# Three unread matmuls behind each tile's sums, and forty ahead of them, in the second layer of a sparse two-layer graph network

## The chip, the cores and the metric

The kernel runs on one core of one Trainium2 chip. The metric is device time in microseconds (us) of one execution, as the median of several runs. The engines of the core are named as the profile names them: PE is TensorE's matmul path and PEld its weight loads, DVE is VectorE, ACT is ScalarE, POOL is GpSimd, and SP is the engine that issues most of the transfers (DMAs).

## The reference, cut to what matters

`x` is 8192 x 128, `adj` is 8192 x 8192 in fp32 (a dense array in which about one entry in 4096 and the whole diagonal are not zero).

```python
# layer 1
r  = x + 0.9 * (adj @ x) + 0.1 * h
x1 = layernorm(r)
# layer 2
pos = (adj > 0); neg = (adj < 0)
node = concat([pos @ x1, neg @ x1]) @ node_weight + node_bias
edge = (adj @ x1) @ edge_weight + edge_bias
out  = layernorm(x1 + relu(node) + edge)
```

## The kernel before

The 8192 rows are worked in 64 tiles of 128 rows, on one core, each engine with an instruction stream of its own; semaphores alone set the order between engines. Nothing is scheduled by a tool: the order in each stream is that of the code.

**Layer 1** reads the whole matrix (268 MB) once, one tile of 4.2 MB at a time. ACT turns a quarter tile into signs in bf16 (L558), PE folds the signs into packed words with bf16 matmuls (L385, 128 x 256 columns each, 32 a tile), and PE, DVE and POOL make from these words a list of the places of the nonzero entries (some tiny bf16 matmuls at L394 to L396 and L409). POOL then fetches by indirect DMA the values (L333) and the rows of `x` (L344), and PE sums them with fp32 matmuls of 128 columns (L424 and L426: three for the listed entries, the third of 64 rows only, and one for the diagonal). DVE normalises.

**Layer 2** (from L446 in the code of PE) doesn't read the matrix again; it uses the lists of layer 1. When the last rows of `x1` have been stored, POOL fetches for each tile three blocks of rows of `x1` (L359, three indirect DMAs a tile, into a ring of eight buffers). PE does for tile t `sums_of(t)`, and then `projections(t - 1)`. `sums_of` is three fp32 matmuls at L460 (128 x 256 columns; the third has 64 rows) and one at L462, all into one bank; `projections` is four fp32 matmuls of 128 columns (L470 to L473), of which two add a bias and have one row only. In the profile each fp32 matmul is two records. ACT copies the sums out of PSUM (L608), makes the picks of the diagonal for tile t + 1 (L601), and later does the ReLU (L615) and the square root (L620). DVE makes the selection matrices ("picks") for a coming tile (L801, L803), two tiles behind the sums that free their buffer, and does the rest of the normalisation (L811 to L836). SP stores the result four tiles at a time (L261). Picks, sums, projections and their copies all have two buffers.

Between the layers PE does one matmul for a check of the lists (L448), waits for the weights of layer 2 (L450), which were issued some 40 us earlier, and then waits at the first `sums_of` for the first three fetched blocks.

Banks of PSUM: layer 2 uses banks 2 to 5, the check uses bank 0; bank 1 held words in layer 1 and is read by nobody in layer 2. `bit_of` (bf16, 128 x 16 x 128) and `ident_b` (bf16 identity) are constants, made at the start of the program.

Of the kernel before, what the change touches and what calls it, by code (L numbers as in the profile page):

```python
# [5 lines left out]
def two_layer_graph_kernel(nc, x, adj, h, wn, bn, we, be, out, x1_rows):  # L6
# [56 lines left out]
    with ctx:  # L63
        def sb(name, shape, dt=fp32):
            return ctx.enter_context(nc.sbuf_tensor(name, shape, dt))
# [7 lines left out]
        def sem(name):  # L73
            return ctx.enter_context(nc.semaphore(name))
# [4 lines left out]
        ident_b = sb("ident_b", [P, P], bf16)  # L79
# [5 lines left out]
        bit_of = sb("bit_of", [P, BITS, P], bf16)  # L85
# [62 lines left out]
        bank = [ctx.enter_context(nc.psum_tensor(f"bank{i}", [P, 512], fp32)) for i in range(8)]  # L148
# [4 lines left out]
        sums2 = bank[2:4]  # L153
        proj2 = bank[4:6]
        judged = bank[0]

        wait_carrier = sem("wait_carrier")
        const_ready = sem("const_ready")
# [32 lines left out]
        def need(eng, s, value):  # L191
            if value > 0:
                eng.wait_ge(s, value)
# [171 lines left out]
        def _(pe):  # L365
# [83 lines left out]
                .then_inc(totals_ready, 1)  # L449
            pe.wait_ge(weights_landed, 64)  # L450

            def sums_of(t):
                i, s = t % 2, t % RING2
                need(pe, gathered2[s], (t // RING2 + 1) * (16 * BLOCKS))
                need(pe, x1_tile_ready, t + 1)
                need(pe, pick2_ready, t + 1)
                need(pe, sumsT2_ready, t - 1)
                for b in range(BLOCKS):
                    n = LAST if b == BLOCKS - 1 else P
                    nc.tensor.matmul(sums2[i][:, 0:2 * P], G2[s][0:n, b, :], pick[i][0:n, b, :, :],  # L460
                                     start=(b == 0), stop=False)
                nc.tensor.matmul(sums2[i][:, 0:2 * P], X1[:, t, :], pick[i][:, BLOCKS, :, :],  # L462
                                 start=False, stop=True).then_inc(sums2_ready, 1)

            def projections(t):
                i = t % 2
                need(pe, sumsT2_ready, t + 1)
                need(pe, var2_ready, t - 1)
                node, edge_out = proj2[i][:, 0:F], proj2[i][:, F:2 * F]
                nc.tensor.matmul(node, sumsT2[i][:, 0, :], Wn[:, 0, :], start=True, stop=False)  # L470
                nc.tensor.matmul(node, ones[0:1, :], bn_row, start=False, stop=True)  # L471
                nc.tensor.matmul(edge_out, sumsT2[i][:, 1, :], We, start=True, stop=False)  # L472
                nc.tensor.matmul(edge_out, ones[0:1, :], be_row, start=False, stop=True)\  # L473
                    .then_inc(proj2_ready, 1)

            for t in range(TILES + 1):
                if t < TILES:
                    sums_of(t)
                if t == 1:
                    pe.wait_ge(bad_ready, 1)  # L480
                    nc.tensor.matmul(judged[:, 0:1], ones[:, :], bad_any[:, :], start=True, stop=True)\
                        .then_inc(judged_ready, 1)
                if t >= 1:
                    projections(t - 1)
# [4 lines left out]
            with pe.If(general > 0):  # L489
                pe.wait_ge(g_blocks_landed, 32)  # L490
                pe.wait_ge(zero_ready, 1)
                for l in (1, 2):
# [25 lines left out]
                    with pe.Fori(0, TILES) as t:  # L518
# [6 lines left out]
                        with pe.Fori(0, TURNS) as u:  # L525
                            turn = t * TURNS + u
                            n = turn * SLOTS
# [453 lines left out]
```

## Time and profile before

| | us |
|---|---|
| median of 3 runs (1195.54 to 1197.55) | 1196.2 |
| the profiled execution's own time | 1195.74 |
| its span, from the first to the last instruction | 1193.9 |
| PE busy | 1031.1 (86%) |
| ACT busy | 647.8 (54%) |
| POOL busy | 584.8 (49%) |
| DVE busy | 551.2 (46%) |

The span has two parts. To about 710 us the matrix is read, at some 415 GB/s. From 746 us to 1188 us layer 2 runs. The page's second part cuts the span into 40 slices of 29.85 us; the row PEclk in it is TensorE's granted clock in tenths of its full 2.4 GHz, so 5 is 1.2 GHz. A timeline row gives the start, the busy time and the number of records merged into it; the time between the starts of two rows of one engine is what the work of the first has taken, since the busy time of the last record also holds its way through the array.

### The profile page before, as it was taken

Reading aid. Unit: us, or ns where it says so; the run is one execution under the profiler, and the core shown is the slowest. Engines: PE = TensorE matmul, PEld = TensorE weight load, DVE = VectorE, ACT = ScalarE, POOL = GpSimd, SP = SyncE. Lnnn points to the kernel's source line nnn. Section 1 sums busy time; section 2 is a strip of 40 time slices with the busy share of each in tenths; the row PEclk is TensorE's granted clock in tenths of the full one; section 3 lists DMA queues with packets and bytes.
Section 4 is the critical chain, followed back from the end, with each engine's and each line's share of the span. In section 5 each row is a group of like instructions: output and inputs, shape, how many; then the busy total and the mean of one; then the engine's idle time right before and its main releaser. Section 6 shows DMA issues by size and latency. Waiting matters only on the chain.

```text
span 1193.9 us, 19879 instructions
## 1 busy us (share of the span) xinstructions
PE 1031.1 (86%) x6787; PEld 691.4 (58%) x6787; DVE 551.2 (46%) x2868; ACT 647.8 (54%) x834; POOL 584.8 (49%) x603
## 2 busy tenths in 40 slices
PE   3887878878788988878878873999999999999998
PEld 2555556656555655555555652666666666666665
DVE  4455545545545555545555455233343343343342
ACT  5878878878878778778778860122222122122121
POOL 4655555555545545545545553774444444444400
PEclk9878878777878678788678675555555555555555
DMA  9999999999999999999999950111111111111100
GB/s 392 418 414 415 414 416 415 416 417 415 413 418 412 414 418 413 413 416 414 414 415 414 406 205 32 35 42 28 27 27 31 27 32 36 27 27 31 27 9 19
DMA packets 61578, 303.65 MB, mean 254 GB/s; under 512 B 18772, under 2 KB 19498, under 8 KB 28708
## 3 DMA queue, kind: packets, MB, share of 16 engines
q1 hardware_dynamic: 43044, 285.43, 58.0%
q0 software_dynamic: 18432, 16.93, 5.4%
q8 instruction: 56, 0.92, 0.3%
q14 instruction: 46, 0.38, 0.1%
HBM read 298.08 MB, written 8.39 MB: 257 GB/s over the span
## 4 chain that ended last, share of the span: by engine, by line
PE 44%; DMA 42%; ACT 5%; DVE 4%; issue 3%; POOL 1%; SPq 0%; POOLq 0%; ACTq 0%
DMA adj<-in_adj 38%; PE bank L460 17%; PE bank L462 6%; ACT signs L558 5%; DMA vals<-in_adj,at 4%; PE bank L472 4%; PE bank L473 4%; PE bank L471 4%; PE bank L385 3%; PE bank L470 2%; PE bank L424 2%; PE bank L409 1%; DVE bit_of L663 1%; DVE pick L748 1%; PE bank L426 1%
## 5 line engine op out<-in xcount | busy, mean ns | idle before, releaser
L558 ACT ACTIVATE signs<-adj 128x2048 bf16<-128x2048 f32 x256 | 487.4, 1907 | 122.7 <-DMA adj<-in_adj 118.7
L385 PE MATMUL bank<-signs,bit_of 128*128 128x256 bf16 x2048 | 361.6, 340 | 74.9 <-ACT signs L558 74.4
L333 POOL DMA_INDIRECT vals<-in_adj,at x192 | 188.7, 983 | 279.5 <-DVE at L741 222.4
L385 PEld LDWEIGHTS bank<-signs,bit_of 128*128 128x128 bf16 x2048 | 231.1, 120 | 161.2 <-ACT signs L558 100.2
L359 POOL DMA_INDIRECT signs<-x_rows,col x192 | 192.5, 1003 | 207.7 <-PE bank L462 150.9
L344 POOL DMA_INDIRECT gathered<-in_x,col x192 | 189.2, 985 | 58.5 <-issue 58.5
L460 PE MATMUL bank<-pick,signs 128*128 128x256 f32 (+1 forms) x384 | 206.2, 686 | 10.5 <-DMA signs<-x_rows,col 10.5
L608 ACT ACTIVATE adj<-bank 128x256 f32<-128x256 f32 x64 | 24.6, 384 | 253.0 <-PE bank L462 253.0
L460 PEld LDWEIGHTS bank<-pick,signs 128*128 128x128 f32 (+1 forms) x384 | 107.3, 319 | 78.2 <-issue 66.5
L801 DVE TENSOR_SCALAR pick<-row_no,rec 128x128 f32<-128x128 f32 x192 | 43.5, 285 | 229.7 <-PE bank L462 229.7
L409 PE MATMUL bank<-entry,place 128*128 128x3 bf16 x2880 | 83.9, 165 | 34.5 <-DVE place L725 34.3
L409 PEld LDWEIGHTS bank<-entry,place 128*128 128x128 bf16 x2880 | 78.8, 99 | 54.0 <-DVE place L725 53.9
L424 PE MATMUL bank<-gathered,pick 128*128 128x128 f32 (+1 forms) x384 | 89.8, 365 | 8.5 <-DMA gathered<-in_x,col 8.4
L682 DVE MAX8 keys<-bank 128x8 f32<-128x256 f32 x128 | 48.9, 424 | 97.3 <-PE bank L385 97.3
L755 DVE SCALAR_TENSOR_TENSOR r<-bank,xg 128x128 f32<-128x128 f32 x64 | 18.7, 291 | 154.8 <-PE bank L426 154.8
L748 DVE TENSOR_SCALAR pick<-row_no,rec,vals 128x128 f32<-128x128 f32 x192 | 54.9, 342 | 56.4 <-DMA vals<-in_adj,at 56.4
L424 PEld LDWEIGHTS bank<-gathered,pick 128*128 128x128 f32 (+1 forms) x384 | 66.7, 236 | 20.6 <-DMA gathered<-in_x,col 8.9
L462 PE MATMUL bank<-pick,X 128*128 128x256 f32 x128 | 78.1, 714 | 0.0
L615 ACT ACTIVATE node<-bank 128x128 f32<-128x128 f32 x64 | 17.8, 278 | 106.9 <-PE bank L473 106.9
L462 PEld LDWEIGHTS bank<-pick,X 128*128 128x128 f32 x128 | 31.9, 310 | 41.7 <-issue 41.7
L803 DVE TENSOR_SCALAR pick<-row_no,rec,vals 128x128 f32<-128x128 f32 x192 | 54.3, 357 | 0.0
L472 PE MATMUL bank<-We,adj 128*128 128x128 f32 x128 | 50.9, 502 | 0.0
(114 smaller groups left out, 1082.4 us busy)
## 6 DMA issues: line engine op xcount, KB each, us to landing
adj<-in_adj SPq DMA_DIRECT2D x256, 1024.0 KB, 18.4
xg<-in_x SPq DMA_DIRECT2D x8, 512.0 KB, 14.2
hg<-in_L_gnn_h SPq DMA_DIRECT2D x8, 512.0 KB, 19.6
x_rows<-X SPq DMA_DIRECT2D x8, 512.0 KB, 20.7
out<-X SPq DMA_DIRECT2D x16, 256.0 KB, 2.1
vals<-in_adj,at POOLq DMA_INDIRECT x192
gathered<-in_x,col POOLq DMA_INDIRECT x192, 5.7
signs<-x_rows,col POOLq DMA_INDIRECT x192, 2.6
```

What stands on the lines that cost most here:

```text
L333: gp.indirect_dma_start(out=vals[0:n, t, b:b + 1], out_offset=None, in_=adj_values, in_offset=bass.IndirectOffsetOnAxis(ap=at[t % 2][0:n, ...
L344: gp.indirect_dma_start(out=G[s][0:n, b, :], out_offset=None, in_=x, in_offset=bass.IndirectOffsetOnAxis(ap=col[0:n, t, b:b + 1], axis=0), ...
L359: gp.indirect_dma_start(out=G2[s][0:n, b, :], out_offset=None, in_=x1_rows, in_offset=bass.IndirectOffsetOnAxis(ap=col[0:n, t, b:b + 1], a ...
L385: last = nc.tensor.matmul(words[i][:, hf * WORDS:(hf + 1) * WORDS], bit_of[:, j, :], sg[i][:, c:c + WORDS], start=False, stop=(q == PARTS ...
L409: last = nc.tensor.matmul(packed[i][:, FIELDS * b:FIELDS * (b + 1)], place[i][:, hf, z:z + P], entry[i][:, hf, k, :], start=(hf == halves[ ...
L424: nc.tensor.matmul(acc1[i][:, 0:F], pick[i][0:n, b, 1, :], G[s][0:n, b, :], start=(b == 0), stop=False)
L460: nc.tensor.matmul(sums2[i][:, 0:2 * P], G2[s][0:n, b, :], pick[i][0:n, b, :, :], start=(b == 0), stop=False)
L462: nc.tensor.matmul(sums2[i][:, 0:2 * P], X1[:, t, :], pick[i][:, BLOCKS, :, :], start=False, stop=True).then_inc(sums2_ready, 1)
L472: nc.tensor.matmul(edge_out, sumsT2[i][:, 1, :], We, start=True, stop=False)
L558: nc.scalar.activation(sg[i][:, q * PW:(q + 1) * PW], A[i][:, q * PW:(q + 1) * PW], ACT.Sign, scale=LIFT).then_inc(signed, 1)
L748: last = ve.tensor_scalar(pick[i][:, b, 1, :], row_no[:, :], rec[:, t, b, ROW:ROW + 1], vals[:, t, b:b + 1], ALU.is_equal, ALU.mult)
L803: last = ve.tensor_scalar(pick[i][:, b, 1, :], row_no[:, :], row, vals[:, t, b:b + 1], ALU.is_equal, ALU.mult)
```

## The change

A helper `stay_busy(n)` issues n bf16 matmuls of 128 x 512 columns (the moving operand is four of the sixteen slices of `bit_of`, the weights are `ident_b`) into bank 1, which is named `unread`. They carry no wait and no increment. PE does forty of them between its wait for the weights and the first `sums_of`, and three right behind each of the 64 `sums_of`, ahead of the projections of the tile before: 40 + 192 matmuls. Nothing else is changed, and the other engines' streams are the same.

```diff
         judged = bank[0]
+        unread = bank[1]
...
             pe.wait_ge(weights_landed, 64)
 
+            def stay_busy(n):
+
+                for _ in range(n):
+                    nc.tensor.matmul(unread[:, :], ident_b[:, :], bit_of[:, 0:4, :], start=True, stop=True)
+
+            stay_busy(40)
+
             def sums_of(t):
...
             for t in range(TILES + 1):
                 if t < TILES:
                     sums_of(t)
+                    stay_busy(3)
                 if t == 1:
```

On PE, at the seam of the layers, the stream of the kernel before reads (L448 is the check, L460 and L462 the sums, L481 the verdict on the check, L470 to L473 the projections):

```order
L448 MATMUL bank<-n_held,ones_b 128x128
L460 MATMUL bank<-pick,signs 128x256 x3
L462 MATMUL bank<-pick,X 128x256
L460 MATMUL bank<-pick,signs 128x256 x3
L462 MATMUL bank<-pick,X 128x256
L481 MATMUL bank<-bad_any,ones 128x1
L470 MATMUL bank<-Wn,adj 128x128
L471 MATMUL bank<-bn_row,ones 128x128
```

The same place in the changed kernel, where lines are numbered 1, 8 or 9 higher (L468 and L470 are now the sums, L478 to L481 the projections, L456 the unread matmuls):

```order
L449 MATMUL bank<-n_held,ones_b 128x128
L456 MATMUL bank<-bit_of,ident_b 128x512 x40
L468 MATMUL bank<-pick,signs 128x256 x3
L470 MATMUL bank<-pick,X 128x256
L456 MATMUL bank<-bit_of,ident_b 128x512 x3
L468 MATMUL bank<-pick,signs 128x256 x3
L470 MATMUL bank<-pick,X 128x256
L456 MATMUL bank<-bit_of,ident_b 128x512 x3
L490 MATMUL bank<-bad_any,ones 128x1
L478 MATMUL bank<-Wn,adj 128x128
L479 MATMUL bank<-bn_row,ones 128x128
```

Forty stand where PE had nothing between the check and the first sums; no instruction has changed its place among the old ones. At the end of layer 2 (the last tile and the last two sets of projections) PE's stream before is:

```order
L460 MATMUL bank<-pick,signs 128x256 x3
L462 MATMUL bank<-pick,X 128x256
L470 MATMUL bank<-Wn,adj 128x128
L471 MATMUL bank<-bn_row,ones 128x128
L472 MATMUL bank<-We,adj 128x128
L473 MATMUL bank<-be_row,ones 128x128
L470 MATMUL bank<-Wn,adj 128x128
```

and now:

```order
L468 MATMUL bank<-pick,signs 128x256 x3
L470 MATMUL bank<-pick,X 128x256
L456 MATMUL bank<-bit_of,ident_b 128x512 x3
L478 MATMUL bank<-Wn,adj 128x128
L479 MATMUL bank<-bn_row,ones 128x128
L480 MATMUL bank<-We,adj 128x128
L481 MATMUL bank<-be_row,ones 128x128
L478 MATMUL bank<-Wn,adj 128x128
```

The three stand behind the matmul that signals the sums, so the copy of the sums on ACT is released as before; they stand ahead of the projections, which come that much later.

## Rows read from the trace of the kernel before

**Rows 1.** The page, second part: granted clock in tenths, 40 slices.

```profile
PEclk9878878777878678788678675555555555555555
```

**Rows 2.** Windows: stretch, its length, each engine's busy time, granted clock, DMA.

```profile
680.00:693.20 13.20, 12.99 (x96) 8.58 (x94) 6.06 (x35) 10.60 (x9) 7.39 (x8) 0.50 1.01 416
693.40:710.30 16.90, 12.29 (x165) 9.44 (x165) 10.45 (x58) 13.23 (x14) 10.09 (x11) 1.00 0.49 189
...
746.00:1188.00 442.00, 441.93 (x1026) 278.30 (x1026) 158.86 (x749) 89.31 (x313) 188.51 (x188) 0.50 0.11 28
```

**Rows 3.** Timeline of PE, one tile of layer 2: start, busy, operation.

```profile
902.27 3.23 PE L460 MATMUL bank<-pick,signs 128*128 128x256 f32 x6
...
906.44 0.63 PE L470 MATMUL bank<-Wn,adj 128*128 128x128 f32 x2
...
909.17 3.23 PE L460 MATMUL bank<-pick,signs 128*128 128x256 f32 x6
```

**Rows 4.** Timeline of PE near the end of layer 1, at either clock.

```profile
681.73 0.39 PE L379 MATMUL bank<-own_word,own_bit 128*128 128x256 bf16 x1
682.33 1.89 PE L385 MATMUL bank<-signs,bit_of 128*128 128x256 bf16 x8 [0.21 <-ACT signs L558]
...
684.14 1.92 PE L424 MATMUL bank<-gathered,pick 128*128 128x128 f32 x6
...
686.58 1.92 PE L385 MATMUL bank<-signs,bit_of 128*128 128x256 bf16 x8
...
689.71 3.58 PE L385 MATMUL bank<-signs,bit_of 128*128 128x256 bf16 x16
...
693.56 0.28 PE L379 MATMUL bank<-own_word,own_bit 128*128 128x256 bf16 x1
693.68 1.04 PE L385 MATMUL bank<-signs,bit_of 128*128 128x256 bf16 x8
...
695.43 1.10 PE L424 MATMUL bank<-gathered,pick 128*128 128x128 f32 x6
...
696.78 1.04 PE L385 MATMUL bank<-signs,bit_of 128*128 128x256 bf16 x8
...
704.18 1.05 PE L385 MATMUL bank<-signs,bit_of 128*128 128x256 bf16 x8 [1.87 <-ACT signs L558]
```

**Rows 5.** Windows about another rise of the clock in layer 1.

```profile
451.00:454.30 3.30, 3.12 (x16) 2.40 (x17) 0.77 (x8) 2.99 (x6) 2.69 (x3) 0.50 1.01 415
454.50:457.70 3.20, 2.40 (x48) 1.93 (x47) 2.31 (x9) 1.89 (x2) 1.00 (x2) 1.00 1.02 412
```

**Rows 6.** Timeline of PE in the first of these two stretches.

```profile
451.18 1.89 PE L385 MATMUL bank<-signs,bit_of 128*128 128x256 bf16 x8 [1.31 <-ACT signs L558]
...
452.99 1.73 PE L424 MATMUL bank<-gathered,pick 128*128 128x128 f32 x6
```

**Rows 7.** Timeline of PE at the seam of the layers.

```profile
735.21 0.31 PE L448 MATMUL bank<-n_held,ones_b 128*128 128x128 bf16 x1
746.07 3.19 PE L460 MATMUL bank<-pick,signs 128*128 128x256 f32 x6 [10.54 <-DMA signs<-x_rows,col]
...
757.37 3.23 PE L460 MATMUL bank<-pick,signs 128*128 128x256 f32 x6
```

**Rows 8.** Timeline of POOL: the first fetch of the second and of the third tile.

```profile
744.82 1.05 POOL L359 DMA_INDIRECT signs<-x_rows,col  x1 [0.31 <-issue]
...
748.72 1.00 POOL L359 DMA_INDIRECT signs<-x_rows,col  x1 [0.30 <-issue]
```

**Rows 9.** Timeline of DVE, its chain behind one tile's sums: first and last.

```profile
906.68 0.68 DVE L801 TENSOR_SCALAR pick<-row_no,rec 128x128 f32<-128x128 f32 x3 [3.71 <-PE bank L462]
...
908.77 0.17 DVE L826 BATCH_NORM_AGGREGATE mv<-stats 128x2 f32<-128x6 f32 x1
```

**Rows 10.** Timeline of PE, the last sums and the last projection.

```profile
1178.27 3.23 PE L460 MATMUL bank<-pick,signs 128*128 128x256 f32 x6
...
1187.34 0.79 PE L473 MATMUL bank<-be_row,ones 1*128 1x128 f32 x2
```

## The prediction, made before the changed kernel had run

> **What bounds the kernel now.** I read the page's slices first. The reader is to see there that the granted clock wanders between 6 and 9 tenths while the matrix is read, and is 5 in every slice of layer 2 [rows 1]. Then the windows: from 746 to 1188 us PE is busy 441.93 of 442.00 us, no other engine more than 188.51, the DMA engines 11%, and the clock is 0.50, that is 1.2 GHz and not 2.4 [rows 2]. So layer 2 is bound by PE alone, at half its clock. Then the timeline of one tile: its sums begin at 902.27, its neighbour's projections at 906.44, the next sums at 909.17: 4.17 + 2.73 = 6.90 us a tile [rows 3]. The third sums begin at 757.37 [rows 7] and the last at 1178.27 [rows 10]; that is 61 tiles in 420.90 us, 6.90 each, so no tile is different. Last the seam: after the check at 735.21 PE does nothing for 10.54 us, until the first fetched rows land at 746.07 [rows 7].
>
> **What the change adds, and what it costs.** One unread matmul is 512 columns of bf16. Eight of 256 columns take 1.89 us at half clock, and a single one takes 0.39 from start to end; (1.89 - 0.39) / 7 = 0.214 us apart. At full clock (1.04 - 0.28) / 7 = 0.109 [rows 4]. Twice the columns are twice that: 0.43 and 0.22 us. Three of them add 1.29 us to a tile at half clock, 0.65 at full clock. Nothing hides this, because PE is the engine that is never idle. Behind them in PE's stream stand the projections, and for those ACT's ReLU and DVE's sum wait; the copy of the sums is released ahead of them.
>
> The forty begin at about 735.5. All at half clock they would take 17.2 us and end at 752.7, 6.6 us after the first rows have landed; all at full clock 8.8 us. I take a rise after 3.6 us, as in the stretch of dense bf16 that begins at 689.71 [rows 4], with the clock at full from 693.4 on [rows 2]: 8.4 matmuls at 0.43, then 31.6 at 0.22, 10.6 us in all. They end at 746.1, as the rows land, and cost nothing.
>
> **What the clock gives back.** A group of three fp32 matmuls and a fourth of the same kind as in layer 2 (128 columns, the third with 64 rows) takes 684.14 to 686.58 = 2.44 us at half clock and 695.43 to 696.78 = 1.35 at full clock [rows 4]: a ratio of 0.553, not 0.5. The one end for layer 2 is 0.5 (3.45 us a tile), the other 1 (6.90, if the clock doesn't rise). I take 0.553, since it is measured on the same kind of matmul: 6.90 x 0.553 = 3.82. With the unread three, 4.47 us a tile.
>
> **Whether the clock rises and stays.** Work alone doesn't raise it: from 680.0 to 693.2 PE was busy 12.99 of 13.20 us at 0.50 [rows 2], and layer 2 shows the same for 442 us. What went before a rise was denser in columns: sixteen bf16 matmuls back to back at 689.71 [rows 4], or eight of them and then fp32 matmuls [rows 6], within 3.3 us, after which the clock was full [rows 5]. The forty are such a stretch, and longer. To stay, less was enough: from 693.4 to 710.3 the clock was 1.00 although PE was busy only 12.29 of 16.90 us [rows 2] and once stood still for 1.87 [rows 4]; some of that work was fp32 [rows 4]. In the changed layer 2 PE is not idle at all and does per 4.47 us the same fp32 work as before per 6.90, and 1536 columns of bf16 besides. That is denser than the stretch that kept the clock. And should it fall once, three unread matmuls and fp32 work behind them look like the stretch of [rows 6], and would raise it again.
>
> The Trainium skill, "TensorE: Matmul & The Clock Gate", in its Part 1 on the clock gate, says that the half rate is the state of an idle TensorE and that a busy one is let up to 2.4 GHz. By that rule taken as it stands layer 2 would be at full clock already, which the trace of this case contradicts (0.50 at 441.93 us busy of 442.00), or else being busy is not what counts, and then unread matmuls on an engine that is already busy might do nothing; the second reading is the first rival.
>
> **What is late next.** POOL needs 744.82 to 748.72 = 3.90 us for one tile's three fetches [rows 8], less than 4.47, so PE stays the bound, with 0.57 us to spare. DVE's chain from the end of one tile's sums to the last step of that turn is 906.68 to 908.94, 2.26 us [rows 9]; the picks that it makes are wanted by PE one sums, two sets of unread matmuls and two sets of projections later: 4.17 x 0.553 + 2 x 0.65 + 2 x 2.73 x 0.553 = 6.6 us. No new wait there.
>
> **The sum.** To the third sums: the first two tiles took 746.07 to 757.37 = 11.30 us; x 0.553 = 6.25, + 1.30 for two sets of unread matmuls, + 0.9 for the second tile's rows, which land 3.90 after the first (749.97) while PE would be free at 746.1 + 2.3 + 0.65 = 749.05. From 746.1 that is 754.6, a gain of 2.8. Then 61 x (6.90 - 4.47) = 148.2. Behind the last sums' start PE has sums and two sets of projections, 4.17 + 2 x 2.73 = 9.6 us; x 0.553 + 0.65 = 6.0, a gain of 3.6. What follows (normalisation of the last tile, last store) is not PE's and stays. Gain 154.6; from the profiled execution's own 1195.74 that leaves 1041.1. The median of the runs is 0.5 us above that execution, so I forecast 1041.
>
> **The rivals.**
>
> 1. *The clock doesn't follow* (the other side). The forty pass, the clock stays at 1.2 GHz or falls as soon as fp32 work is most of what PE does. Then a tile takes 6.90 + 1.29 = 8.19 us, 64 x 1.29 = 82.6, and the forty come 6.6 us late: 1195.7 + 89 = 1285. For it: fp32 work alone has never raised the clock in 442 us. Against: mixed work raised it [rows 5, 6], and loose work kept it [rows 2]. It decides from where more than two thirds of the tiles run at half clock, since a tile loses 1.29 there and gains 2.43 at full clock. Chance 0.07.
> 2. *The clock swings*, as in layer 1, where the slices show 6 to 9 [rows 1]. With half the tiles at each clock a tile takes (4.47 + 8.19) / 2 = 6.33, a gain of 62 x 0.57 = 35: 1160. Against: layer 1 has stretches in which PE waits for ACT [rows 4], layer 2 none. Chance 0.05.
> 3. *Another engine takes over.* If POOL's fetches took 30% longer beside a busier DVE (5.07 instead of 3.90), a tile would take 0.60 more: 1041 + 61 x 0.60 = 1078. For it: POOL has only 0.57 us to spare. Against: the fetches at the seam took 1.00 to 1.05 us each [rows 8]. Chance 0.05.
> 4. *The unread matmuls cost nothing*, because they fill the times in which fp32 weights are loaded. Then POOL is the bound, at 3.90: 1041 - 61 x 0.57 = 1006. Chance 0.03.
>
> **How the numbers follow.** My forecast has 0.80. Its own range is set by the ratio: 0.50 gives 4.10 us a tile and 1019, 0.60 gives 4.79 and 1061. Taking in most of rival 3, the range is 1019 to 1078. Faster by over 0.2% (what a measurement here can tell from no change) are all but rival 1: 0.92, with 0.01 for a swing that happens to balance; slower 0.07.
>
> **What would show it.** PEclk 9 in the slices of layer 2 from about 740 us on, and 1.00 in a window from 750 to the end; a rise some 3 to 7 us after the first of the forty; L468 starts 4.4 to 4.5 us apart; the span of layer 2 near 285 us; POOL idle about 0.5 us a tile, released by PE. A clock of 0.50 with sums 8.2 us apart would make me wrong by rival 1, and sums 3.9 apart with PE waiting for fetched rows by rival 4.

## The result, and the profile after

The changed kernel took 1038.2 us as the median of 4 runs (1037.79 to 1039.73), the kernel before 1196.88 in the same rounds (1195.54 to 1197.61): a ratio of 0.868, 95% interval 0.866 to 0.869. Forecast were 1041 us and 1019 to 1078. The profiled execution took 1039.73 us, its span 1037.9.

The page's second part after (answers to [rows 1]); the digits are tenths, 40 slices of 25.9 us:

```profile
PE   3778887797878788878789888877699999999997
PEclk9988786967797768688776877796799999999999
```

From the thirtieth slice on, that is from some 752 us, the clock is 9 in every slice. The windows (columns as in [rows 2]):

```profile
746.00:1032.00 286.00, 283.93 (x1202) 181.32 (x1222) 161.10 (x753) 91.00 (x314) 188.28 (x189) 1.00 0.16 44
```

PE is as busy as before, 283.93 of 286.00 us, at 1.00 in place of 0.50; DVE, ACT and POOL do the same work in less time. PE's timeline at the seam (answers to [rows 7]):

```profile
736.38 0.31 PE L449 MATMUL bank<-n_held,ones_b 128*128 128x128 bf16 x1
736.92 10.38 PE L456 MATMUL bank<-bit_of,ident_b 128*128 128x512 bf16 x39 [0.22 <-issue]
747.21 1.76 PE L468 MATMUL bank<-pick,signs 128*128 128x256 f32 x6
...
750.80 1.76 PE L468 MATMUL bank<-pick,signs 128*128 128x256 f32 x6 [0.76 <-DMA signs<-x_rows,col]
...
755.45 1.76 PE L468 MATMUL bank<-pick,signs 128*128 128x256 f32 x6
```

The forty (39 are on record) fill the time in which PE had waited, and the first sums follow without a wait. Layer 1 ended 1.2 us later in this execution (736.38 for 735.21). The second sums wait 0.76 us for their rows, the third begin at 755.45. One tile in the middle, and the end (answers to [rows 3] and [rows 10]):

```profile
901.62 1.76 PE L468 MATMUL bank<-pick,signs 128*128 128x256 f32 x6
903.31 0.70 PE L470 MATMUL bank<-pick,X 128*128 128x256 f32 x2
903.85 0.81 PE L456 MATMUL bank<-bit_of,ident_b 128*128 128x512 bf16 x3
904.49 0.38 PE L478 MATMUL bank<-Wn,adj 128*128 128x128 f32 x2
...
906.05 1.76 PE L468 MATMUL bank<-pick,signs 128*128 128x256 f32 x6
...
1025.64 1.76 PE L468 MATMUL bank<-pick,signs 128*128 128x256 f32 x6
```

A tile takes 906.05 - 901.62 = 4.43 us, and (1025.64 - 755.45) / 61 = 4.43 in the mean. The three unread matmuls are 904.49 - 903.85 = 0.64 of it. What was behind the sums still has room (waits between 760 and 1030 us: total, times, longest):

```profile
ACT adj L617 <- PE bank L470: 111.5, 61, 1.9
DVE pick L810 <- PE bank L470: 101.5, 59, 1.7
...
POOL signs L360 <- PE bank L470: 10.8, 18, 0.8
```

**The kernel before doesn't have one time.** Beside the experiments below it ran 21 times more, on three chips, and 4 times as a copy. Twelve of these 25 runs lie at 1194 to 1198 us, the others anywhere down to 1008.71. Its mean granted clock goes with the time: 0.669 at 1197.18, 0.735 at 1107.13, 0.781 at 1062.94, 0.836 at 1008.71. The mean of the 25 is 1153 us. So the ratio above holds against the runs in which layer 2 stayed at 1.2 GHz throughout, which all four that it rests on were, by their times.

### The profile page after: what moved, and what is told of

The parts are those of the page before. It is cut to its first block, busy times and chain, and to the rows that moved or that the text cites. A ratio compares the mean times of both kernels' runs of the same rounds, so it can differ in the third digit from the quotient of the medians.

```text
span 1037.9 us, 20319 instructions
## 1 busy us (share of the span) xinstructions
PE 879.2 (85%) x6996; PEld 597.9 (58%) x7019; DVE 552.4 (53%) x2868; ACT 649.2 (63%) x834; POOL 583.4 (56%) x603
## 4 chain that ended last, share of the span: by engine, by line
DMA 54%; PE 31%; ACT 5%; issue 4%; DVE 3%; POOL 2%; POOLq 0%; SPq 0%; ACTq 0%
DMA adj<-in_adj 48%; PE bank L468 10%; DMA vals<-in_adj,at 5%; ACT signs L567 5%; PE bank L456 4%; PE bank L470 4%; PE bank L480 3%; PE bank L481 3%; PE bank L479 3%; PE bank L386 2%; PE bank L478 1%; PE bank L425 1%; DVE bit_of L672 1%; DVE pick L757 1%; POOL vals L334 1%
## 5 line engine op out<-in xcount | busy, mean ns | idle before, releaser
L386 PE MATMUL bank<-signs,bit_of 128*128 128x256 bf16 x2048 | 354.5, 336 | 82.2 <-ACT signs L567 81.8
L386 PEld LDWEIGHTS bank<-signs,bit_of 128*128 128x128 bf16 x2048 | 228.3, 118 | 163.1 <-ACT signs L567 105.2
L468 PE MATMUL bank<-pick,signs 128*128 128x256 f32 (+1 forms) x384 | 112.4, 413 | 0.8 <-DMA signs<-x_rows,col 0.8
L468 PEld LDWEIGHTS bank<-pick,signs 128*128 128x128 f32 (+1 forms) x384 | 62.2, 187 | 33.5 <-issue 21.2
L456 PE MATMUL bank<-bit_of,ident_b 128*128 128x512 bf16 x209 | 57.7, 389 | 1.3 <-issue 0.2
L573 ACT ACTIVATE discard<-bank 128x512 bf16<-128x512 f32 x64 | 37.6, 587 | 26.1 <-DVE keys L691 25.7
L470 PE MATMUL bank<-pick,X 128*128 128x256 f32 x128 | 44.7, 431 | 0.0
```

What stands on the lines that cost most here:

```text
L386: last = nc.tensor.matmul(words[i][:, hf * WORDS:(hf + 1) * WORDS], bit_of[:, j, :], sg[i][:, c:c + WORDS], start=False, stop=(q == PARTS ...
L456: nc.tensor.matmul(unread[:, :], ident_b[:, :], bit_of[:, 0:4, :], start=True, stop=True)
```

## The experiments

Four theories were set against one another. A: the forty lift the clock, layer 2's own work then keeps it. B: the three keep it, or the type of the numbers does. W: the clock falls where PE waits for fetched rows, and the three only keep PE slower than POOL. C: it is a question of how densely PE streams, and the three count for that.

**The forty alone.**

```diff
                     sums_of(t)
-                    stay_busy(3)
```

> The forty ahead of layer 2 stand, the three behind each tile's sums are gone. Theory A (what lifts the clock and what keeps it are two things: layer 2's own fp32 work is enough to keep it once it is at full): granted clock 1.00 in layer 2 to the end, PE needs 4.43 - 0.65 = 3.78 us a tile, less than POOL's 3.90, so POOL's fetches set the pace: last rows at 746.1 + 63 x 3.90 = 991.8, then some 11 us of last sums, projections, normalisation and store, + 1.8: 1005 us. Theory B (the bf16 columns in each tile are what keeps it): the clock falls to 0.50 within a few tiles, 6.90 us a tile, 1190 to 1198 us.

Measured: 1149.67 us, 1134.53 to 1181.38 in four runs: neither. Windows of the shortest run, and PE's timeline where the clock falls:

```profile
737.00:738.00 1.00, 1.00 (x4) 0.40 (x3) 0.60 (x5) 0.29 (x1) 0.00 (x0) 0.62 0.00 0
...
800.00:820.00 20.00, 19.93 (x86) 13.24 (x84) 13.30 (x67) 8.26 (x28) 15.43 (x16) 1.00 0.16 44
820.00:829.80 9.80, 8.95 (x37) 5.93 (x38) 5.83 (x29) 3.61 (x12) 7.44 (x8) 1.00 0.23 62
830.00:840.00 10.00, 10.00 (x25) 6.32 (x24) 3.88 (x20) 2.38 (x8) 7.87 (x8) 0.50 0.13 34
```

```profile
736.17 9.38 PE L456 MATMUL bank<-bit_of,ident_b 128*128 128x512 bf16 x39 [0.22 <-issue]
746.48 1.76 PE L468 MATMUL bank<-pick,signs 128*128 128x256 f32 x6 [0.93 <-DMA signs<-x_rows,col]
...
789.60 1.76 PE L468 MATMUL bank<-pick,signs 128*128 128x256 f32 x6 [0.68 <-DMA signs<-x_rows,col]
...
820.00 1.76 PE L468 MATMUL bank<-pick,signs 128*128 128x256 f32 x6
...
824.02 1.76 PE L468 MATMUL bank<-pick,signs 128*128 128x256 f32 x6 [0.17 <-DMA signs<-x_rows,col]
...
828.55 2.01 PE L468 MATMUL bank<-pick,signs 128*128 128x256 f32 x6 [0.68 <-DMA signs<-x_rows,col]
830.49 1.22 PE L470 MATMUL bank<-pick,X 128*128 128x256 f32 x2
```

The forty begin at 736.17, and the clock rises 1.6 us later. It was full from 738 to 830 us without any unread matmul in the tiles. PE had then caught up with POOL; it waits 0.17 and then 0.68 us for rows, and in the sums behind that wait the clock is back at half (1.22 us for L470, not 0.70), where it stays to the end. The wait can't be all of it, though: one of the same 0.68 us at 789.60 passed without a fall, and so did 0.93 and 1.13 us ahead of the first two sums. What was open: is it the waiting, or the missing columns?

**The three alone.**

```diff
-            stay_busy(40)
```

> The three behind each tile's sums stand, the forty are gone. Theory A (a mix of bf16 and fp32 work lifts the clock, as it did at 451 us in the trace of before): two to four tiles at 8.19 us, then 4.43: 1040 to 1055 us. Theory B (it takes a long pure stretch of bf16): clock 0.50 throughout, 64 x 1.29 us more than before: about 1279 us.

Measured: 1054.41 and 1039.95 us. In the profiled one of 1054.41 the windows are:

```profile
746.00:782.20 36.20, 35.39 (x80) 20.73 (x83) 9.55 (x44) 6.02 (x20) 27.67 (x29) 0.50 0.14 35
782.50:1040.00 257.50, 256.50 (x1087) 164.30 (x1106) 146.86 (x694) 82.56 (x288) 160.61 (x160) 1.00 0.16 43
```

So with three unread matmuls among the fp32 work the clock rises without the forty, here after 36 us; in the run of 1039.95 it was earlier, by its time. Against these two runs the forty are worth 1.7 to 16 us. That the three are what lifted it isn't shown by two runs alone, since the kernel before rises in some runs without them.

**Forty in fp32**, ahead of layer 2, none in the tiles.

```diff
-                    nc.tensor.matmul(unread[:, :], ident_b[:, :], bit_of[:, 0:4, :], start=True, stop=True)
+                    nc.tensor.matmul(unread[:, 0:P], ident[:, :], ident[:, :], start=True, stop=True)
...
-                    stay_busy(3)
```

> The forty ahead of layer 2 are fp32 matmuls of 128 x 128 with the identity as both operands, all of the same 128 rows, and the three in each tile are gone. Theory A (any stretch in which columns stream without pause lifts the clock, whatever their type; in layer 2 the pauses at each change of rows are what kept it down): the same as the forty of bf16 alone, clock 1.00, about 1005 us. Theory B (fp32 doesn't count): clock 0.50 in layer 2, the forty take 17 us and end 6.5 us late: 1198 to 1204 us.

Measured: 1163.09 and 1126.06 us. The forecast times were wrong, since the forty alone don't keep the clock, but the question is answered by the windows:

```profile
737.00:742.20 5.20, 5.20 (x26) 5.20 (x26) 4.68 (x20) 1.57 (x5) 0.00 (x0) 0.50 0.25 101
742.40:796.80 54.40, 52.09 (x248) 36.25 (x246) 32.47 (x158) 17.54 (x57) 41.77 (x42) 1.00 0.17 45
797.00:1150.00 353.00, 353.00 (x820) 222.34 (x820) 129.23 (x611) 71.98 (x253) 150.46 (x150) 0.50 0.11 29
```

Dense fp32 lifts the clock 5.4 us after its first matmul (736.88), so fp32 counts. It falls at 796.9, in the sums behind a wait of 1.24 us for rows.

**Forty of one row**, ahead, none in the tiles.

```diff
-                    nc.tensor.matmul(unread[:, :], ident_b[:, :], bit_of[:, 0:4, :], start=True, stop=True)
+                    nc.tensor.matmul(unread[:, :], ones_b[0:1, :], word_no[:, :, :], start=True, stop=True)
...
-                    stay_busy(3)
```

> As the forty alone, but each of the forty has one row of 512 columns of bf16 in place of 128 rows; the columns stream as densely. Theory A (streamed columns lift the clock, however many rows work on them): clock 1.00 some 3 to 7 us after the first of the forty, as with 128 rows. Theory B (rows that lie idle don't count, so layer 2's one-row and 64-row matmuls are worth little too): clock 0.50 through all of the forty, which then take 40 x 0.427 = 17.1 us and end 6.5 us late: about 1203 us, unless layer 2 rises by itself later.

Measured: 1201.72 us in the profiled run; 1005.09 in the other, of which there is no trace. Its mean clock of 0.833 says that layer 2 was at full clock there; whether the rise came in the forty or behind them isn't known. In the trace:

```profile
734.86 17.24 PE L456 MATMUL bank<-word_no,ones_b 1*128 1x512 bf16 x40
752.03 3.23 PE L468 MATMUL bank<-pick,signs 128*128 128x256 f32 x6
```

40 matmuls in 17.17 us without a pause, 0.43 each, the clock at 0.50 all the while; with 128 rows it rose 1.6 to 3.7 us after the first, in all six traces that have such a forty. In this trace, then, the one-row matmuls didn't lift the clock. Layer 2 has two of them in each tile's projections, and one of 64 rows in its sums.

**One instead of three.**

```diff
-                    stay_busy(3)
+                    stay_busy(1)
```

> Forty ahead, one instead of three behind each tile's sums. PE needs 4.43 - 2 x 0.215 = 4.00 us a tile at full clock, still more than POOL's 3.90 to 4.0. Theory W (the clock falls where PE stands waiting for fetched rows; the three keep PE just slower than POOL): it hardly waits, clock 1.00 to the end, 1038.2 - 61 x 0.43 = 1012 us. Theory C (the three's own columns are what holds the clock): a third of them is not enough, the clock falls on the way as in the forty alone: 1080 to 1180 us.

Measured: 1011.1 us, 1010.14 to 1012.29 in four runs, the clock 1.00 throughout in the profiled one:

```profile
748.00:1002.00 254.00, 252.61 (x1060) 167.00 (x1081) 151.11 (x745) 95.00 (x310) 188.22 (x186) 1.00 0.16 49
```

Two of the three can go, and each costs (1038.2 - 1011.1) / 61 / 2 = 0.22 us a tile. This alone doesn't part W from C, since one matmul both adds columns and keeps PE from waiting (0.3 us in all between 760 and 1000 us).

**Two fetches instead of three**, forty ahead, none in the tiles. POOL leaves out the third block's rows. The edit doesn't touch PE's matmuls: PE still does all three of the sums, the third on whatever the buffer holds, so its work is that of the forty alone, and the sums are not the reference's.

```diff
-                for b in range(BLOCKS):
+                for b in range(BLOCKS - 1):
...
-                need(pe, gathered2[s], (t // RING2 + 1) * (16 * BLOCKS))
+                need(pe, gathered2[s], (t // RING2 + 1) * (16 * (BLOCKS - 1)))
...
-                    stay_busy(3)
```

> Forty ahead, none in the tiles, and POOL fetches two of the three blocks of rows of each tile (the third block's rows are left out of the sums). POOL needs 2.6 us a tile, so PE never waits for rows, with no unread matmul in layer 2. Theory W (waiting lets the clock fall): clock 1.00 to the end, 3.79 us a tile, 1038.2 - 61 x 0.64 = 999 us. Theory C (the columns of the three hold it): it falls on the way, 1080 to 1196 us.

Measured: 996.73 and 997.07 us. With POOL out of the way PE never waits, and keeps its clock on layer 2's own work alone:

```profile
752.38 1.76 PE L468 MATMUL bank<-pick,signs 128*128 128x256 f32 x6
```

```profile
748.00:986.00 238.00, 237.99 (x1008) 159.09 (x1006) 150.51 (x743) 95.48 (x311) 126.21 (x124) 1.00 0.17 51
```

So the three are not needed for their columns, as long as PE has its rows.

**Row changes in place of the three**, forty ahead.

```diff
-                    stay_busy(3)
+                    for _ in range(2):
+                        nc.tensor.matmul(unread[:, 0:1], ones_b[0:1, :], ones_b[0:1, 0:1], start=True, stop=True)
+                        nc.tensor.matmul(unread[:, 0:1], ident_b[:, :], ones_b[:, 0:1], start=True, stop=True)
```

> Forty ahead; in place of the three, four matmuls of one column that change between 1 row and 128 rows, so that PE is slowed by four row changes of some 0.2 us (0.8 us a tile, about 4.6 us in all) and streams no columns for it. PE is slower than POOL and doesn't wait for rows. Theory W (only waiting for rows lets the clock fall): clock 1.00 to the end, 1038 + 61 x 0.15 = 1047 us. Theory C (it is a question of how much PE streams, and the three count for that): the clock falls on the way: 1080 to 1250 us.

Measured: 1227.34 and 1229.59 us. The clock fell in the fifth tile, and stayed down:

```profile
748.00:762.90 14.90, 13.94 (x68) 9.04 (x68) 7.79 (x34) 4.66 (x16) 11.24 (x13) 1.00 0.12 33
763.10:1220.00 456.90, 456.72 (x1208) 271.77 (x1206) 150.86 (x714) 84.50 (x298) 175.42 (x175) 0.50 0.09 26
```

```profile
758.39 1.76 PE L473 MATMUL bank<-pick,signs 128*128 128x256 f32 x6 [0.18 <-DMA signs<-x_rows,col]
...
762.71 2.97 PE L473 MATMUL bank<-pick,signs 128*128 128x256 f32 x6
```

Between the last wait, of 0.18 us, and the fall lies a whole tile in which PE waited for nothing. W in its strict form is wrong: PE was kept slower than POOL here too, and the clock fell without a wait. What fits all these runs is C with both kinds of pause: the clock goes by how much streams through the array's rows, and waits, row changes and idle rows all take from it. That is inferred. The four added matmuls bring row changes and idle rows together, so no run parts the one from the other, and none shows why a wait of 0.68 us was followed by a fall once and not the other time.

**No row changes and no unread matmuls.** The kernel before, with 128 rows in every matmul of layer 2; the added rows are multiplied by zeros.

```diff
-                    n = LAST if b == BLOCKS - 1 else P
-                    nc.tensor.matmul(sums2[i][:, 0:2 * P], G2[s][0:n, b, :], pick[i][0:n, b, :, :],
+                    nc.tensor.matmul(sums2[i][:, 0:2 * P], G2[s][:, b, :], pick[i][:, b, :, :],
...
-                nc.tensor.matmul(node, ones[0:1, :], bn_row, start=False, stop=True)
+                nc.tensor.matmul(node, ones[:, :], bn_all[:, :], start=False, stop=True)
```

(The matmul of the edge bias is changed likewise. `bn_all` and `be_all` are 128 x 128, cleared by POOL at the start, with the bias in the first row; SP waits for that before it loads the weights of layer 2.)

> No unread matmul at all: the kernel before, with the third block of the sums (64 rows) and the two biases (1 row) given 128 rows, the added rows multiplied by zeros, so that PE never changes its rows in layer 2. At half clock a tile takes 8 x 0.427 + 8 x 0.213 = 5.12 us. Theory A (the pauses at row changes kept the clock down): the clock rises within the first tiles by itself, PE needs about 2.6 us a tile, POOL's 3.90 set the pace: 1003 to 1010 us. Theory B (fp32 work never lifts it): clock 0.50, 1197 - 64 x 1.78 = 1083 us.

Measured: 1005.27 us, 1004.51 to 1006.28 in four runs: 33 us less than the changed kernel, and as theory A of that text has it. Here layer 2's own fp32 work lifts the clock, in its first two tiles. The windows, and PE's timeline about the one stretch in which the clock fell:

```profile
740.00:751.00 11.00, 5.82 (x14) 4.43 (x15) 6.39 (x32) 0.96 (x3) 8.47 (x9) 0.50 0.13 35
751.00:996.00 245.00, 182.49 (x1014) 157.80 (x1012) 151.41 (x747) 91.45 (x312) 182.58 (x184) 0.99 0.18 50
```

```profile
788.89 1.56 PE L463 MATMUL bank<-pick,signs 128*128 128x256 f32 x6 [2.07 <-DMA signs<-x_rows,col]
...
913.78 1.76 PE L463 MATMUL bank<-pick,signs 128*128 128x256 f32 x6 [2.05 <-DMA signs<-x_rows,col]
915.33 1.06 PE L465 MATMUL bank<-pick,X 128*128 128x256 f32 x2
...
916.61 0.63 PE L474 MATMUL bank<-bn_row,ones 128*128 128x128 f32 x2
917.04 0.63 PE L475 MATMUL bank<-We,adj 128*128 128x128 f32 x2
...
917.89 1.72 PE L463 MATMUL bank<-pick,signs 128*128 128x256 f32 x6
919.45 0.59 PE L465 MATMUL bank<-pick,X 128*128 128x256 f32 x2
```

PE waits about 1 us a tile for POOL here. Behind a wait of 2.05 us, at 913.78, the clock fell, and it was full again in the sums of the next tile; behind waits of 2.07 (788.89), 1.90 and 1.81 us it didn't fall. Three quarters busy (182.49 of 245.00) and at 0.99, against 441.93 of 442.00 and 0.50 before [rows 2]. This edit takes away the idle rows and the row changes at once, so their shares stay open.

**The spread, on another chip:** the kernel before, the changed one and this last one, each again.

> The kernel before, unchanged, to catch its own spread: beside the other kernels it took 1196 to 1197 us in most runs, but also 1042.9, 1175.4, 1008.7, 1062.9, 1088.0, 1107.1 and 1139.0. Theory E (layer 2 of before lies at the edge: now and then its own sums lift the clock, late or early, and a wait for rows lets it fall again): runs anywhere from 1005 to 1198 us; in a profile of a shorter one the granted clock goes to 1.00 at some point after 746 us with no unread matmul there, sums then come some 3.8 to 3.9 us apart. Theory F (something else in the core was different in those runs): the clock stays 0.50 in layer 2 and another part of the span is shorter.

> The changed kernel, unchanged, on the same chip as the kernel before again. Theory E: its forty and three take it clear of the edge on both sides, so every run lies within 1036 to 1042 us, whatever the kernel before does there. Theory F: it spreads as the kernel before does.

> The kernel with 128 rows in every matmul of layer 2 and no unread ones, again, on the same chip. Theory E: denser work lifts the clock in the first tiles and lifts it again after each fall, so all runs lie within 1003 to 1009 us, POOL's fetches setting the pace. Theory F: it spreads as the kernel before does, towards 1083 us where the clock stays down.

Measured: before 1196.07, 1194.45, 1195.14 and 1094.48 (and 1115.94 to 1197.32 in the 7 runs beside them); changed 1037.03 to 1038.99; without row changes 1002.46 to 1006.29. The two changed kernels are steady, the kernel before is not. None of its shorter runs was caught in a trace: that its clock rises in layer 2 by itself rests on the mean clock of those runs, and on the forty alone and the two fetches, whose traces show the same tiles at full clock.

## Why the prediction was right, and where it was not

- **The fp32 work at full clock** (ratio 0.553, 3.82 us a tile): 4.43 - 0.64 = 3.79, a ratio of 0.549. The same kind of matmul, taken from layer 1 at either clock, gave the number to 1%; halving would have given 3.45.
- **Three unread matmuls** (0.65 us a tile): 0.64 in the trace, 0.22 each by taking two away.
- **The forty** (a rise after 3.6 us, 10.6 us in all): first at 736.92, half clock to 740.5, the first sums at 747.21, 10.3 us later and without a wait. That it was 3.6 us again is luck: the same forty rose after 1.6 us in the forty alone, and after 1.6 to 3.7 over six traces. It costs little, since PE then waits for the first rows anyway.
- **What is late next** (nothing, POOL at 3.90): PE waited for rows once, 0.76 us at the second sums, and was the bound from there on. But POOL did not idle 0.5 us in every tile: PE released it 18 times, for 10.8 us in all, and 8.7 of these behind 950 us, since the eight buffers let it run ahead until then.
- **The sum**: 61 x (6.90 - 4.43) = 150.7 for 148.2 forecast; the profiled execution, whose layer 1 ended 1.2 us later, took 1039.7 for 1041.1.
- **Whether the clock stays** came out, by a reason that was only half right. The comparison with the loose stretch of layer 1 took layer 2's fp32 work for enough, and the three for a surplus. That stretch ends where the clock fell: eight matmuls take 1.83 us from 710.28 on, as at half clock (the line is below), 6 us behind the wait of 1.87. So it had shown how long the clock outlasted loose work, 17 us, and not that it stays. Without the three the clock fell, at 830 and at 797 us, once PE was as fast as POOL. The three do hold it, as far as these runs tell, by keeping PE at 4.43 us a tile, behind POOL's 3.90, without thinning its work: two fetches instead of three did the same with none of the three, and slowing PE by row changes did not. And nearly all of layer 1's loose work has 128 rows, where layer 2 changes its rows six times a tile; busy time was the wrong measure to compare the two by.

```profile
710.28 1.83 PE L385 MATMUL bank<-signs,bit_of 128*128 128x256 bf16 x8 [0.49 <-ACT signs L558]
```

- **"Work alone doesn't raise it"** was too strong. fp32 work alone raised it without row changes, and the kernel before, unchanged, went up in about half of its later runs, by its times and mean clocks. That its time of 1196 us could itself be 1009 was no rival of mine and should have been the fifth: its layer 2 seems to lie at the edge of the rise. That the four runs of it in the comparison held no such run was luck, as far as the later 25 tell. Had the rounds of the comparison held such runs, the ratio would have been nearer 0.9 (1038 to the mean of 1153), or over 1 against the shortest run.
- **The rivals**: rival 1 is answered by the clock of 1.00, rival 3 by POOL's fetches, which still took 1.00 us each in the mean, and rival 4 by the 0.64 us of the three. Rival 2 (the clock swings) is what the forty alone do, though not in turns: up once, down once.
- The rule of the Trainium skill that was weighed, in "TensorE: Matmul & The Clock Gate", Part 1, that a busy TensorE is let up to full rate, holds here only if busy is not read from the busy row: 75% busy ran at 0.99 without row changes, 100% at 0.50 with them. The same page of the Trainium skill, in "Why this matters for your kernels", warns of idle gaps between bursts of matmuls; in these runs falls came behind waits of 0.68 and 1.24 us, where row changes and idle rows had already thinned the work, and once without a wait; other waits, up to 1.13 us in the forty alone and 1.87 us in layer 1 [rows 4], were not followed by one at once.

## What to carry to other kernels

If PE is all busy and the granted clock is 0.50, look at what its matmuls leave idle (few rows, changes of the number of rows, waits), and make the work itself dense: giving the thin matmuls all 128 rows, with zeros, cost PE nothing here and was worth 33 us more than unread matmuls. Unread matmuls are the second best: use as few as keep the engine just slower than its supplier (one was enough, and two more cost 27 us). And time a kernel whose PE sits at half clock many times before calling a gain: its own time may have two ends.

## What the runs showed of the hardware that was not expected

- A change of the number of rows between fp32 matmuls costs PE time. From start to start a projection of 128 columns takes 0.72 us at half clock and 0.41 at full where the rows change (L471 to L472 before, L479 to L480 after), 0.43 and 0.22 where they don't (L474 to L475 without row changes, at 916.61 above): 0.29 and 0.19 us a change, six changes a tile. Before, at half clock:

```profile
900.10 0.79 PE L471 MATMUL bank<-bn_row,ones 1*128 1x128 f32 x2
900.82 0.80 PE L472 MATMUL bank<-We,adj 128*128 128x128 f32 x2
```

- Forty one-row matmuls of 512 columns, without a pause, ran 17.17 us at 0.50 in one trace; with forty of 128 rows the clock rose after 1.6 to 3.7 us in six.
- fp32 matmuls lift the clock as bf16 ones do: forty of them, back to back, 5.4 us after the first in one trace, and layer 2's own work, with 128 rows everywhere, within its first two tiles.
- The same program took 1008.71 us and 1197.18 us in one set of runs on one chip, with a mean granted clock of 0.836 and 0.669.
